# Wide gate and up products for the first two expert pairs, placed between the steps of the gating

## The chip, the cores and the metric

One Trainium2 chip, eight cores, one launch. Each core works through one sequence of the batch (100 query rows of width 512) with its own copy of all weights; nothing passes between the cores. The time is the device time of the slowest core, in microseconds. Each core has TensorE (matmuls, weight loads beside them), VectorE (DVE), ScalarE (ACT), GpSimd (POOL) and SyncE (SP), whose queue here issues nearly all DMAs.

## The reference, cut to what matters

Two gated blocks run one after the other; the last step of the second is a mixture of eight experts in which each expert chooses its rows:

```python
x = x + tanh(g_xattn[0]) * xattn0(layernorm(x), ctx)
x = x + tanh(g_ffn[0]) * ffn0(layernorm(x))
x = x + tanh(g_xattn[1]) * xattn1(layernorm(x), ctx)
x = x + tanh(g_ffn[1]) * ffn1(layernorm(x))

def ffn1(x):                                   # x (8, 100, 512); E = 8; I = 2048
    logits = einsum('bsd,ed->bse', x, gate_w)
    affinity = transpose(softmax(logits, -1), (0, 2, 1))
    gating, idx = top_k(affinity, k)           # k = 100 // 8 * 2 = 24 rows of each expert
    x_in = x[bidx, idx]                        # (8, 8, 24, 512)
    h = silu(x_in @ w_gate[e].T) * (x_in @ w_up[e].T)
    x_e = h @ w_down[e].T
    return zeros_like(x).at[bidx, idx].add(gating[..., None] * x_e)
```

## The kernel before

`trunk_stage` does everything up to the last residual of the second attention; `mixture_stage` does `ffn1`. Only `mixture_stage` is touched.

**The weights.** The three matrices of each expert are cut into 1 MB pieces: four gate, four up and four down pieces for each of eight experts, 96 in all. A pair is the gate and the up piece of the same 512 inner columns, so there are 32 pairs, and pairs 0 to 3 belong to expert 0. `ORDER` lists the pieces as they are used: gate 0, up 0, gate 1, up 1, gate 2, up 2, down 0, gate 3, up 3, down 1 and so on. They go through a ring of 22 slots in SBUF. The first 19 pieces are loaded during `trunk_stage`, numbers 19, 20 and 21 at the start of `mixture_stage`, and each later piece n is issued by SP after a wait for `w_used` to reach n - 21, that is once the matmuls on piece n - 22 are over (L1080 to L1082). SP issues them in order. Pieces are numbered from 0 here.

**The gating.** TensorE, DVE and ACT hand each other short steps: the rows are normalised (`xs`) and turned (`xT`); four matmuls give the logits (L1114); softmax gives `aff`; it is turned (L1117); DVE finds the 24 largest of each expert in three rounds (L1264 to L1268); the mask is turned back (L1119); a matmul with a triangle of ones counts ranks (L1122); DVE compares ranks with slot numbers and gets the one-hot `hot` (L1275). A matmul of `xs` with `hot` gathers the chosen rows of every expert into `xe` (L1126, copied out at L1217 and L1278). DVE scales `hot` by `aff` into `gated` (L1282), which eight transposes and a copy make into `scatter` (L1134, L1219).

**The expert loop.** `product` (L1142) multiplies 24 chosen rows with a piece: four matmuls with a stationary operand of 32 columns each, whose results go to four groups of 32 partitions of one PSUM bank. These are four partial sums over quarters of the contraction. ACT copies the gate product out (L1225), DVE the up product (L1289). `turn` (L1165) turns a pair's products with 8 matmuls against `both`, a 128 x 24 matrix that also adds the four partial sums. Then follow silu (L1231), the product of both halves (L1295) and, two pairs later, the down piece. An f32 matmul shows as two MATMUL records.

The order on each engine is the order of the code. Before the change no piece is used until the gather is done and copied out.

Of the kernel before, what the change touches and what calls it, by code (L numbers as in the profile page):

```python
# [14 lines left out]
P = 128  # L15
NCORES = 8
NQ, D, NK = 100, 512, 722
# [7 lines left out]
BANK = 512  # L25
INNER = 2048
PIECE = 2048
NE = 8
CAP = NQ // NE * 2
# [11 lines left out]
NPAIRS = NE * PAIRS  # L41
DOWN_LAG = 2
LAST_DOWNS = 2 * DOWN_LAG
ORDER = []
for pair in range(NPAIRS):
    ORDER += [("gate", pair), ("up", pair)]
# [990 lines left out]
def mixture_stage(nc, S, A, out):  # L1037

    with ExitStack() as ctx:
# [6 lines left out]
        xs, xT = values[:, 0:D], values[:, D:D + DC * NQ].rearrange("p (c q) -> p c q", c=DC)  # L1046
        keys = S.KT1[:].rearrange("p c k -> p (c k)")
        parts = keys[:, 0:4 * BANK].rearrange("p (n b) -> p n b", n=4)
        y_parts = values[:, 2 * D:4 * D].rearrange("p (n d) -> p n d", n=2)
        gated = values[:, 4 * D:4 * D + NE * 4 * ST].rearrange("p (e a s) -> p e a s", e=NE, a=4)  # L1050
        xe = sb("xe", [P, DC, NE, ST])
# [5 lines left out]
        hot = sb("hot", [P, NE, CAP])  # L1057
        scatter = keys[:, 4 * BANK:4 * BANK + NE * NQ].rearrange("p (e q) -> p e q", e=NE)
        both = sb("both", [P, CAP])
        sg = sb("sg", [P, 2, 4 * CAP])  # L1060
        gu = ps("gu", [P, 3, BANK])
# [11 lines left out]
        with nc.Block() as block:  # L1073
# [30 lines left out]
            @block.tensor  # L1104
            def _(pe):

                pe.wait_ge(xs_ready, 1)
                for c in range(DC):
                    last = nc.tensor.transpose(rb[:, c * NQ:(c + 1) * NQ], xs[0:NQ, c * P:(c + 1) * P], S.ident[0:NQ, 0:NQ])  # L1109
                last.then_inc(xT_mm, 1)  # L1110
                pe.wait_ge(xT_ready, 1)
                pe.wait_ge(gw_in, 16)
                for c in range(DC):
                    last = nc.tensor.matmul(yb[0:NQ, 0:NE], xT[:, c, :], gwT[:, c, :], start=(c == 0), stop=(c == DC - 1))  # L1114
                last.then_inc(logit_mm, 1)
                pe.wait_ge(aff_ready, 1)
                nc.tensor.transpose(rb[0:NE, 0:NQ], aff[0:NQ, :], S.ident[0:NQ, 0:NQ]).then_inc(affT_mm, 1)  # L1117
                pe.wait_ge(mask_ready, 1)
                nc.tensor.transpose(yb[0:NQ, 0:NE], maskT[:], S.ident[0:NE, 0:NE]).then_inc(mask_mm, 1)  # L1119
                pe.wait_ge(mask_out, 1)  # L1120
                pe.wait_ge(pool_own, 3)
                nc.tensor.matmul(rb[0:NQ, 0:NE], upto[0:NQ, :], mask[0:NQ, :], start=True, stop=True).then_inc(rank_mm, 1)  # L1122

                pe.wait_ge(hot_ready, 1)
                for c in range(DC):
                    last = nc.tensor.matmul(gu[:, c // 2, (c % 2) * NE * CAP:(c % 2 + 1) * NE * CAP], xs[0:NQ, c * P:(c + 1) * P],  # L1126
                                            hot[0:NQ].rearrange("q e s -> q (e s)"), start=True, stop=True)
                    if c % 2 == 1:
                        last.then_inc(gather_mm, 1)

                def scatter_rows():
                    pe.wait_ge(gated_ready, 1)
                    for e in range(NE):
                        last = nc.tensor.transpose(fb[:, e // 4, (e % 4) * NQ:(e % 4 + 1) * NQ], gated[0:NQ, e].rearrange("q a s -> q (a s)"), S.ident[0:NQ, 0:NQ])  # L1134
                    last.then_inc(scat_mm, 1)

                def product(n, bank, operand, start, stop):

                    pe.wait_ge(*S.expert_piece_in(n))
                    w = S.expert_place(n)  # L1140
                    for t in range(4):
                        last = nc.tensor.matmul(bank[t * ST:(t + 1) * ST, :], operand(t), w[:, t * BANK:(t + 1) * BANK], start=start, stop=stop)  # L1142
                    last.then_inc(w_used, 1)

                def gate_or_up(n):
                    matrix, p = ORDER[n]
                    g = 2 * p + (matrix == "up")
                    if g >= 3:
                        if (g - 3) % 2:
                            pe.wait_ge(up_out, (g - 3) // 2 + 1)  # L1150
                        else:
                            pe.wait_ge(gate_out, (g - 3) // 2 + 1)
                    product(n, gu[:, g % 3, :], lambda t: xe[:, t, p // PAIRS, :], True, True)

                def turn(p):

                    pe.wait_ge(gate_out, p + 1)
                    if p >= 2:
                        pe.wait_ge(h_ready, p - 1)
                    for k in range(2):  # L1160
                        if k == 1:
                            pe.wait_ge(up_out, p + 1)
                        for t in range(4):
                            at = (4 * k + t) * CAP
                            last = nc.tensor.matmul(fb[:, p % 2, at:at + CAP], parts[:, 2 * (p % 2) + k, t * P:(t + 1) * P], both[:], start=True, stop=True)  # L1165
                    last.then_inc(turn_mm, 1)

                def down(n):
                    p = ORDER[n][1]
                    e, k = p // PAIRS, p % PAIRS  # L1170
                    if k == 0 and e >= 2:
                        pe.wait_ge(y_out, e - 1)
                    pe.wait_ge(h_ready, p + 1)
                    product(n, y_banks[e % 2], lambda t: hT[:, p % HT, t, :], k == 0, k == PAIRS - 1)
                    if k == 0 and 1 <= e < NE - 1:
                        combine(e - 1)

                def combine(e):
                    pe.wait_ge(y_out, e + 1)
                    nc.tensor.matmul(ob[0:NQ, :], scatter[:, e, :], y_parts[:, e % 2, :], start=(e == 0), stop=(e == NE - 1)).then_inc(comb_mm, 1)  # L1180

                pe.wait_ge(xe_low, 1)
                pe.wait_ge(xe_up, 1)
                pe.wait_ge(zeros_done, 3)
                for n, (matrix, p) in enumerate(ORDER):
                    if matrix == "down":
                        down(n)
                        if p == NPAIRS - LAST_DOWNS:
                            turn(NPAIRS - 1)
                    else:  # L1190
                        gate_or_up(n)
                        if (matrix, p) == ("up", 0):
                            scatter_rows()
                        if (matrix, p) == ("gate", NPAIRS - 1):
                            combine(NE - 2)
                        if matrix == "gate" and p >= 1:
                            if p == 1:
                                pe.wait_ge(scat_out, 1)
                                pe.wait_ge(pool_own, 6)
                            turn(p - 1)  # L1200
                combine(NE - 1)

            @block.scalar
            def _(act):
# [8 lines left out]
                act.wait_ge(top_ready, 1)  # L1213
                nc.scalar.activation(exps[0:NQ, :], yb[0:NQ, 0:NE], ACT.Exp, bias=neg_top[0:NQ, :], accum_out=total[0:NQ, :]).then_inc(exp_done, 1)
                table_of(ACT.Silu)
                act.wait_ge(gather_mm, 1)
                nc.scalar.copy(xe[:, 0:2, :, 0:CAP], gu[:, 0, 0:2 * NE * CAP].rearrange("p (c e s) -> p c e s", c=2, e=NE)).then_inc(xe_low, 1)  # L1217
                act.wait_ge(scat_mm, 1)
                nc.scalar.copy(scatter.rearrange("s (h e) q -> s h (e q)", h=2), fb[:, :, 0:4 * NQ]).then_inc(scat_out, 1)  # L1219

                def gate_leaves(n, p):
                    act.wait_ge(w_used, n + 1)
                    if p >= 2:
                        act.wait_ge(turn_mm, p - 1)
                    nc.scalar.copy(parts[:, 2 * (p % 2), :], gu[:, 2 * p % 3, :]).then_inc(gate_out, 1)  # L1225

                def silu(p):
                    act.wait_ge(turn_mm, p + 1)
# [9 lines left out]

                for n, (matrix, p) in enumerate(ORDER):

                    if matrix == "gate":
                        gate_leaves(n, p)
                    if matrix == "up" and p >= 1:
                        silu(p - 1)
                    if matrix == "down" and p == NPAIRS - LAST_DOWNS:
                        silu(NPAIRS - 1)
                    if matrix == "down" and p % PAIRS == PAIRS - 1:
                        y_sums(p // PAIRS)

            @block.vector  # L1250
            def _(dve):
# [23 lines left out]
                nc.vector.tensor_tensor(hot[0:NQ], rank[0:NQ, :].unsqueeze(2).broadcast_to([NQ, NE, CAP]),  # L1275
                                        slot[0:NQ, :].unsqueeze(1).broadcast_to([NQ, NE, CAP]), ALU.is_equal).then_inc(hot_ready, 1)
                dve.wait_ge(gather_mm, 2)
                nc.vector.tensor_copy(xe[:, 2:4, :, 0:CAP], gu[:, 1, 0:2 * NE * CAP].rearrange("p (c e s) -> p c e s", c=2, e=NE)).then_inc(xe_up, 1)  # L1278
                dve.wait_ge(hot_ready, 1)
                dve.wait_ge(zeros_done, 3)  # L1280
                for k in range(4):
# [3 lines left out]
                def up_leaves(n, p):  # L1285
                    dve.wait_ge(w_used, n + 1)
                    if p >= 2:
                        dve.wait_ge(turn_mm, p - 1)
                    nc.vector.tensor_copy(parts[:, 2 * (p % 2) + 1, :], gu[:, (2 * p + 1) % 3, :]).then_inc(up_out, 1)  # L1289

                def hidden(p):
                    dve.wait_ge(silu_done, p + 1)
# [140 lines left out]
```

## Time and profile before

| | us |
|---|---|
| median of 2 runs | 499.96 (498.58 and 501.34) |
| the profiled execution's own time | 497.06 |
| its span, slowest core (core 7) | 495.4 |
| spans of cores 0 to 7 | 487.4, 493.2, 486.0, 494.5, 494.5, 490.4, 494.5, 495.4 |

The profiled execution took 1.7 us more than the span of its slowest core, and 2.9 us less than the median. Times inside the kernel are counted from the start of the span of core 7, unless another core is named. On that core TensorE is busy for 390.9 us (79% of the span), DVE for 150.5, ACT for 159.3, POOL for 26.1; the DMA queue of the weights fills 75.7% of the sixteen DMA engines' span.

In the rows below, a timeline row gives start, duration, engine, line, operation, output <- inputs, shapes and count, and in brackets the idle time before it and what ended it. A window row gives the stretch, its length, busy time and instruction count of PE, PEld (weight loads), DVE, ACT and POOL, the granted TensorE clock (1.00 is 2.4 GHz, 0.50 is 1.2 GHz), the busy share of the DMA engines and what they moved in GB/s.

### The profile page before, as it was taken

What the parts mean: (1) busy time and instruction counts of PE and PEld (TensorE: products, weight loads), DVE (VectorE), ACT (ScalarE), POOL (GpSimd) and SP (SyncE); (2) the same over time, 40 slices, a digit from 0 to 9 for tenths busy, and PEclk for the clock granted to TensorE, in tenths of its full rate; (3) what the DMA queues carried; (4) which work ended last, traced back from release to release, by engine and by line L of the source; (5) the groups of instructions that cost most, each with busy time, mean ns of one, the idle gap of its engine ahead of it and who ended that gap; (6) DMA issues with size and microseconds to landing.
All of it is one profiled execution on the core that took longest, in us unless ns stands there. A gap on an engine that the chain in (4) does not pass through costs nothing.

```text
span 495.4 us, 7515 instructions; the slowest of 8 cores (486.0 to 495.4 us)
## 1 busy us (share of the span) xinstructions
PE 390.9 (79%) x3188; PEld 233.2 (47%) x3188; DVE 150.5 (30%) x275; ACT 159.3 (32%) x252; POOL 26.1 (5%) x42
## 2 busy tenths in 40 slices
PE   2917997999799775695599999858776879779693
PEld 2916553888566522573355454325323325324440
DVE  2430787235746397213412112101010100010010
ACT  3336285677753377343221221101100101101110
POOL 1011142000202300002000000000000000000000
PEclk9977996799989955598589999987596777575786
DMA  7895247443994997000779999999999999999991
GB/s 183 262 302 218 85 171 255 165 124 97 319 319 159 310 320 260 3 3 9 249 226 315 338 337 336 339 337 338 319 341 329 343 336 343 340 329 339 333 341 40
DMA packets 19725, 125.20 MB, mean 253 GB/s; under 512 B 3108, under 2 KB 3236, under 8 KB 4972
## 3 DMA queue, kind: packets, MB, share of 16 engines
q1 hardware_dynamic: 19692, 124.72, 75.7%
q8 instruction: 25, 0.41, 0.3%
q14 instruction: 8, 0.07, 0.0%
HBM read 124.51 MB, written 0.20 MB: 252 GB/s over the span
## 4 chain that ended last, share of the span: by engine, by line
DMA 34%; PE 15%; DVE 1%; ACT 1%; issue 1%; SPq 0%
DMA ring<-in_moe_gate 20%; DMA ring<-in_moe_down 7%; DMA ring<-in_moe_up 7%; PE moe_gu L1142 6%; PE moe_fb L1165 5%; PE moe_rb L1142 1%; PE moe_yb L1142 1%; PE moe_gu L1126 1%; PE moe_ob L1180 1%; SPq L1378 0%; PE moe_fb L1134 0%; PE moe_yb L1114 0%; DVE work L1267 0%; PE moe_rb L1109 0%; ACT KT L1219 0%
## 5 line engine op out<-in xcount | busy, mean ns | idle before, releaser
L1142 PE MATMUL moe_gu<-ring,xe 128*32 128x512 f32 x512 | 82.5, 726 | 17.1 <-DMA ring<-in_moe_gate 15.2
L1165 PEld LDWEIGHTS moe_fb<-both,KT 128*128 128x128 f32 x512 | 71.0, 222 | 33.1 <-issue 31.8
L1289 DVE COPY KT<-moe_gu 128x512 f32<-128x512 f32 x32 | 22.1, 692 | 204.3 <-PE moe_gu L1142 204.3
L1165 PE MATMUL moe_fb<-both,KT 128*128 128x24 f32 x512 | 74.3, 296 | 0.3 <-ACT KT L1225 0.3
L1225 ACT COPY KT<-moe_gu 128x512 f32<-128x512 f32 x32 | 18.7, 586 | 120.1 <-PE moe_gu L1142 120.1
L500 PE MATMUL trunk_big<-w,ctxT 128*128 128x512 f32 (+1 forms) x144 | 41.2, 434 | 0.0
L1142 PEld LDWEIGHTS moe_gu<-ring,xe 128*32 128x32 f32 x512 | 12.9, 118 | 51.0 <-issue 45.5
L1142 PE MATMUL moe_rb<-ring,hT 128*32 128x512 f32 x128 | 21.9, 761 | 14.9 <-DMA ring<-in_moe_down 14.9
L500 PEld LDWEIGHTS trunk_big<-w,ctxT 128*128 128x128 f32 (+1 forms) x144 | 27.3, 197 | 11.8 <-issue 5.7
L1142 PE MATMUL moe_yb<-ring,hT 128*32 128x512 f32 x128 | 21.9, 764 | 8.7 <-DMA ring<-in_moe_down 8.7
L1231 ACT ACTIVATE sg<-moe_fb 128x96 f32<-128x96 f32 x32 | 8.0, 251 | 56.5 <-PE moe_fb L1165 56.5
L704 ACT ACTIVATE tern<-ring,neg_round 128x2048 fp8e4<-128x2048 f32 x12 | 24.0, 1997 | 6.0 <-DVE ring L849 6.0
L524 PE MATMUL trunk_big<-ctxT,w 128*128 128x362 f32 x96 | 18.1, 354 | 9.1 <-ACT ctxT L671 9.1
L471 POOL TENSOR_TENSOR V<-V,bias_v 128x512 f32<-128x512 f32 (+1 forms) x12 | 18.6, 1547 | 118.6 <-ACT V L695 118.6
L249 ACT ACTIVATE work<-trunk_big 128x1200 f32<-128x1200 f32 x16 | 18.7, 1170 | 18.7 <-PE trunk_big L241 18.7
L637 PE MATMUL trunk_big<-KT,QM 32*100 32x361 f32 x64 | 17.2, 713 | 6.2 <-ACT work L800 6.2
L524 PEld LDWEIGHTS trunk_big<-ctxT,w 128*128 128x128 f32 x96 | 17.8, 210 | 9.1 <-issue 9.1
L497 PE MATMUL trunk_big<-ctxT,w 128*128 128x362 f32 (+1 forms) x96 | 19.8, 359 | 0.0
L700 ACT ACTIVATE tern<-ring 128x2048 fp8e4<-128x2048 f32 x9 | 17.2, 1907 | 7.6 <-DMA ring<-in_ffn 7.6
L274 DVE RECIPROCAL rden<-trunk_big 128x100 f32<-128x100 f32 x8 | 6.3, 782 | 41.2 <-PE trunk_big L266 41.2
L497 PEld LDWEIGHTS trunk_big<-ctxT,w 128*128 128x128 f32 x96 | 17.2, 206 | 0.9 <-issue 0.2
L1142 PEld LDWEIGHTS moe_rb<-ring,hT 128*32 128x32 f32 x128 | 3.8, 123 | 28.6 <-issue 26.0
(190 smaller groups left out, 423.8 us busy)
## 6 DMA issues: line engine op xcount, KB each, us to landing
ring<-in_moe_gate SPq DMA_DIRECT2D x32, 1024.0 KB, 32.7
ring<-in_moe_up SPq DMA_DIRECT2D x32, 1024.0 KB, 32.7
ring<-in_moe_down SPq DMA_DIRECT2D x32, 1024.0 KB, 33.3
ring<-in_ffn SPq DMA_DIRECT2D x12, 1024.0 KB, 8.4
ring<-in_kv SPq DMA_DIRECT2D x3, 1024.0 KB, 14.7
ring<-in_wq SPq DMA_DIRECT2D x2, 1024.0 KB, 11.4
ring<-in_wo SPq DMA_DIRECT2D x2, 1024.0 KB, 12.5
ring<-in_ctx SPq DMA_DIRECT2D x4, 361.0 KB, 8.5
```

Of the source, the lines that this page charges most:

```text
L249: self.nc.scalar.activation(self.S.ET[:, n % 2].rearrange("p g t q -> p g (t q)"), self.banks[:, :, 0:CHUNKS * NQ], ACT.Exp).then_inc(self ...
L471: nc.gpsimd.tensor_tensor(values, values, S.bias_v[0:SIZES[j], :], ALU.add).then_inc(v_ready, 1)
L497: last = nc.tensor.matmul(bank[:, 0:cols.stop - cols.start], w[:, sw, i * D + o * P:i * D + (o + 1) * P], ctxT[:, sc, i, cols], start=star ...
L500: last = nc.tensor.matmul(bank[0:SIZES[g], :], ctxT[:, sc, i, g * P:g * P + SIZES[g]], w[:, sw, i * D:(i + 1) * D], start=start, stop=stop)
L524: last = nc.tensor.matmul(unit_bank(u)[:, 0:cols.stop - cols.start], W[0][:, sw, i * D + o * P:i * D + (o + 1) * P], ctxT[:, sc, i, cols], ...
L637: last = nc.tensor.matmul(pair_banks(i)[0:NQ, 2 * k + half, 0:KHALF], S.QM[r:r + DH, c, 0, :], KT1[r:r + DH, c, half * KHALF:(half + 1) * ...
L700: nc.scalar.activation(tern[:, n, k, :], piece("f", 4 * n + k), ACT.Abs, accum_out=S.abs_part[:, n, k:k + 1], saturate=False).then_inc(abs ...
L704: nc.scalar.activation(tern[:, n, k, :], piece("f", 4 * n + k), ACT.Sign, bias=S.neg_round[:], saturate=False).then_inc(tern_ready, 1)
L1142: last = nc.tensor.matmul(bank[t * ST:(t + 1) * ST, :], operand(t), w[:, t * BANK:(t + 1) * BANK], start=start, stop=stop)
L1165: last = nc.tensor.matmul(fb[:, p % 2, at:at + CAP], parts[:, 2 * (p % 2) + k, t * P:(t + 1) * P], both[:], start=True, stop=True)
L1225: nc.scalar.copy(parts[:, 2 * (p % 2), :], gu[:, 2 * p % 3, :]).then_inc(gate_out, 1)
L1289: nc.vector.tensor_copy(parts[:, 2 * (p % 2) + 1, :], gu[:, (2 * p + 1) % 3, :]).then_inc(up_out, 1)
```

## The change

The gate and up products of pairs 0 and 1 (pieces 0 to 3) are computed for all 100 rows, straight from `xT`, before or while it is decided which rows expert 0 takes. Each is four matmuls ("slices") that accumulate in one bank, with 100 stationary columns and 512 moving columns. Two slices of piece 0 stand ahead of the turning of `aff`, two more and the first of piece 1 ahead of the turning of the mask, one ahead of the rank matmul, two ahead of the gather; all of piece 2 comes behind the gather, then `scatter_rows` and `turn(0)`, then all of piece 3. `turn(0)` and `turn(1)` multiply by `hot` of expert 0 in place of `both`, and so choose the 24 rows. The gather writes to `fb` in place of `gu`, so `scatter_rows`, which uses `fb` too, waits for the copies to `xe`. The copy of the first gate product stands ahead of ACT's copy to `xe`, and copies of these products cover 100 partitions.

```diff
+FULL_PAIRS = 2
...
+                def full_slices(n, slices):
+                    matrix, p = ORDER[n]
+                    g = 2 * p + (matrix == "up")
+                    if slices[0] == 0:
+                        if g == 3:
+                            pe.wait_ge(gate_out, 1)
+                        pe.wait_ge(*S.expert_piece_in(n))
+                    w = S.expert_place(n)
+                    for t in slices:
+                        last = nc.tensor.matmul(gu[0:NQ, g % 3, :], xT[:, t, :], w[:, t * BANK:(t + 1) * BANK], start=(t == 0), stop=(t == 3))
+                    if slices[-1] == 3:
+                        last.then_inc(w_used, 1)
+
+                full_slices(0, (0, 1))
                 pe.wait_ge(aff_ready, 1)
                 nc.tensor.transpose(rb[0:NE, 0:NQ], aff[0:NQ, :], ...).then_inc(affT_mm, 1)
+                full_slices(0, (2, 3))
+                full_slices(1, (0,))
                 pe.wait_ge(mask_ready, 1)
                 nc.tensor.transpose(yb[0:NQ, 0:NE], maskT[:], ...).then_inc(mask_mm, 1)
+                full_slices(1, (1,))
...
+                full_slices(1, (2, 3))
                 pe.wait_ge(hot_ready, 1)
                 for c in range(DC):
-                    last = nc.tensor.matmul(gu[:, c // 2, ...], xs[0:NQ, c * P:(c + 1) * P],
+                    last = nc.tensor.matmul(fb[:, c // 2, ...], xs[0:NQ, c * P:(c + 1) * P],
...
                 def scatter_rows():
+                    pe.wait_ge(xe_low, 1)
+                    pe.wait_ge(xe_up, 1)
                     pe.wait_ge(gated_ready, 1)
...
+                    rows, chosen = (slice(0, NQ), hot[0:NQ, 0, :]) if p < FULL_PAIRS else (slice(0, P), both[:])
...
-                            last = nc.tensor.matmul(fb[:, p % 2, at:at + CAP], parts[:, 2 * (p % 2) + k, t * P:(t + 1) * P], both[:], ...)
+                            last = nc.tensor.matmul(fb[:, p % 2, at:at + CAP], parts[rows, 2 * (p % 2) + k, t * P:(t + 1) * P], chosen, ...)
...
                 for n, (matrix, p) in enumerate(ORDER):
+                    if n < 2 * FULL_PAIRS:
+                        if n >= 2:
+                            full_slices(n, range(4))
+                        if matrix == "gate" and p == 1:
+                            scatter_rows()
+                            pe.wait_ge(scat_out, 1)
+                            turn(0)
+                        continue
...
             # ScalarE
+                gate_leaves(0, 0)
                 act.wait_ge(gather_mm, 1)
-                nc.scalar.copy(xe[:, 0:2, :, 0:CAP], gu[:, 0, ...]).then_inc(xe_low, 1)
+                nc.scalar.copy(xe[:, 0:2, :, 0:CAP], fb[:, 0, ...]).then_inc(xe_low, 1)
```

## Rows read from the trace of the kernel before

**Rows 1.** The page, span in 40 equal slices: DMA share and GB/s.
```profile
DMA  7895247443994997000779999999999999999991
GB/s 183 262 302 218 85 171 255 165 124 97 319 319 159 310 320 260 3 3 9 249 226 315 338 337 336 339 337 338 319 341 329 343 336 343 340 329 339 333 341 40
```
**Rows 2.** Windows of core 7 (columns explained above).
```profile
231.00:248.64 17.64, 8.43 (x36) 5.78 (x40) 6.81 (x27) 4.50 (x9) 2.69 (x9) 0.52 0.59 180
248.64:261.00 12.36, 12.07 (x92) 6.31 (x88) 2.40 (x5) 2.92 (x6) 0.00 (x0) 0.85 0.80 250
261.00:271.00 10.00, 10.00 (x90) 5.22 (x82) 1.70 (x4) 1.68 (x5) 0.00 (x0) 1.00 0.99 312
271.00:311.00 40.00, 40.00 (x333) 21.40 (x333) 6.82 (x16) 8.45 (x19) 0.00 (x0) 1.00 1.00 338
311.00:471.00 160.00, 122.62 (x702) 56.60 (x705) 14.47 (x34) 17.16 (x39) 0.00 (x0) 0.73 0.99 336
471.00:484.00 13.00, 11.15 (x75) 5.10 (x74) 1.96 (x5) 1.34 (x4) 0.00 (x0) 0.88 0.93 331
```
**Rows 3.** The chain that ended last, its late part (start, duration, what).
```profile
299.40 33.27 DMA ring<-in_moe_gate
...
452.75 33.73 DMA ring<-in_moe_down
...
486.62 1.64 PE moe_rb L1142 x8
```
**Rows 4.** Timeline of SP's queue: issues of pieces 19, 22, 23, 24, 25.
```profile
232.56 0.42 SPq L1378 DMA_DIRECT2D ring<-in_moe_gate  x1
...
248.64 0.33 SPq L1378 DMA_DIRECT2D ring<-in_moe_gate  x1
250.34 0.33 SPq L1378 DMA_DIRECT2D ring<-in_moe_up  x1
253.10 0.33 SPq L1378 DMA_DIRECT2D ring<-in_moe_down  x1
256.31 0.33 SPq L1378 DMA_DIRECT2D ring<-in_moe_gate  x1
```
**Rows 5.** Timeline of core 7, gating to the first turning of products.
```profile
238.57 0.33 PE L1117 MATMUL moe_rb<-ident,aff 100*8 100x100 f32 x1 [1.11 <-DVE aff L1261]
...
241.37 0.25 PE L1119 MATMUL moe_yb<-ident,maskT 8*100 8x8 f32 x1 [2.48 <-DVE maskT L1268]
...
243.03 2.93 PE L1126 MATMUL moe_gu<-hot,V 100*128 100x192 f32 x8 [0.65 <-DVE hot L1275]
...
246.47 1.15 DVE L1282 TENSOR_TENSOR V<-hot,aff 100x192 f32<-100x192 f32 x4
...
246.66 3.64 PE L1142 MATMUL moe_gu<-ring,xe 128*32 128x512 f32 x16 [0.70 <-issue]
...
250.22 1.59 PE L1134 MATMUL moe_fb<-ident,V 100*128 100x100 f32 x8
...
251.86 0.83 ACT L1219 COPY KT<-moe_fb 128x800 f32<-128x800 f32 x1 [6.66 <-PE moe_fb L1134]
...
253.31 1.94 PE L1165 MATMUL moe_fb<-both,KT 128*128 128x24 f32 x16 [0.29 <-ACT KT L1225]
```
**Rows 6.** Timeline of core 7: one wide f32 matmul of the trunk.
```profile
227.40 1.10 PE L282 MATMUL trunk_big<-ring,xn 128*100 128x512 f32 x2
```
**Rows 7.** Chain from 240 us on, packed pieces at 2.4 GHz.
```profile
259.00 0.99 PE moe_gu L1142 x8
260.00 0.86 PE moe_yb L1142 x8
```
**Rows 8.** Windows of cores 1, 3 and 6 from the issue of piece 22.
```profile
250.80:263.16 12.36, 11.86 (x100) 6.13 (x92) 2.40 (x5) 3.19 (x7) 0.00 (x0) 0.97 0.91 304
251.70:264.06 12.36, 12.01 (x92) 6.31 (x88) 2.39 (x5) 2.89 (x6) 0.00 (x0) 0.86 0.92 279
248.10:260.46 12.36, 12.18 (x92) 6.31 (x88) 2.40 (x5) 2.99 (x6) 0.00 (x0) 0.85 0.88 280
```

More of the change, by code:

```diff
@@ L1122, in _ @@
                 nc.tensor.matmul(rb[0:NQ, 0:NE], upto[0:NQ, :], mask[0:NQ, :], start=True, stop=True).then_inc(rank_mm, 1)
+                full_slices(1, (2, 3))
                 pe.wait_ge(hot_ready, 1)
                 for c in range(DC):
-                    last = nc.tensor.matmul(gu[:, c // 2, (c % 2) * NE * CAP:(c % 2 + 1) * NE * CAP], xs[0:NQ, c * P:(c + 1) * P],
+                    last = nc.tensor.matmul(fb[:, c // 2, (c % 2) * NE * CAP:(c % 2 + 1) * NE * CAP], xs[0:NQ, c * P:(c + 1) * P],
                                             hot[0:NQ].rearrange("q e s -> q (e s)"), start=True, stop=True)
@@ L1164, in turn @@
                             at = (4 * k + t) * CAP
-                            last = nc.tensor.matmul(fb[:, p % 2, at:at + CAP], parts[:, 2 * (p % 2) + k, t * P:(t + 1) * P], both[:], start=True, stop=True)
+                            last = nc.tensor.matmul(fb[:, p % 2, at:at + CAP], parts[rows, 2 * (p % 2) + k, t * P:(t + 1) * P], chosen, start=True, stop=True)
                     last.then_inc(turn_mm, 1)
@@ L1180, in combine @@
                     nc.tensor.matmul(ob[0:NQ, :], scatter[:, e, :], y_parts[:, e % 2, :], start=(e == 0), stop=(e == NE - 1)).then_inc(comb_mm, 1)
-                pe.wait_ge(xe_low, 1)
-                pe.wait_ge(xe_up, 1)
                 pe.wait_ge(zeros_done, 3)
                 for n, (matrix, p) in enumerate(ORDER):
+                    if n < 2 * FULL_PAIRS:
[6 more added lines that the diff above has]
+                        continue
                     if matrix == "down":
@@ L1191, in _ @@
                         gate_or_up(n)
-                        if (matrix, p) == ("up", 0):
-                            scatter_rows()
                         if (matrix, p) == ("gate", NPAIRS - 1):
@@ L1196, in _ @@
                         if matrix == "gate" and p >= 1:
-                            if p == 1:
-                                pe.wait_ge(scat_out, 1)
+                            if p == FULL_PAIRS + 1:
                                 pe.wait_ge(pool_own, 6)
@@ L1215, in _ @@
                 table_of(ACT.Silu)
[L1216 to L1219, printed above, removed]
                 def gate_leaves(n, p):
@@ L1224, in gate_leaves @@
                         act.wait_ge(turn_mm, p - 1)
-                    nc.scalar.copy(parts[:, 2 * (p % 2), :], gu[:, 2 * p % 3, :]).then_inc(gate_out, 1)
+                    rows = slice(0, NQ if p < FULL_PAIRS else P)
+                    nc.scalar.copy(parts[rows, 2 * (p % 2), :], gu[rows, 2 * p % 3, :]).then_inc(gate_out, 1)
+                gate_leaves(0, 0)
+                act.wait_ge(gather_mm, 1)
+                nc.scalar.copy(xe[:, 0:2, :, 0:CAP], fb[:, 0, 0:2 * NE * CAP].rearrange("p (c e s) -> p c e s", c=2, e=NE)).then_inc(xe_low, 1)
+                act.wait_ge(scat_mm, 1)
+                nc.scalar.copy(scatter.rearrange("s (h e) q -> s h (e q)", h=2), fb[:, :, 0:4 * NQ]).then_inc(scat_out, 1)
                 def silu(p):
@@ L1239, in _ @@
                 for n, (matrix, p) in enumerate(ORDER):
-                    if matrix == "gate":
+                    if matrix == "gate" and n > 0:
                         gate_leaves(n, p)
@@ L1277, in _ @@
                 dve.wait_ge(gather_mm, 2)
-                nc.vector.tensor_copy(xe[:, 2:4, :, 0:CAP], gu[:, 1, 0:2 * NE * CAP].rearrange("p (c e s) -> p c e s", c=2, e=NE)).then_inc(xe_up, 1)
+                nc.vector.tensor_copy(xe[:, 2:4, :, 0:CAP], fb[:, 1, 0:2 * NE * CAP].rearrange("p (c e s) -> p c e s", c=2, e=NE)).then_inc(xe_up, 1)
                 dve.wait_ge(hot_ready, 1)
@@ L1288, in up_leaves @@
                         dve.wait_ge(turn_mm, p - 1)
-                    nc.vector.tensor_copy(parts[:, 2 * (p % 2) + 1, :], gu[:, (2 * p + 1) % 3, :]).then_inc(up_out, 1)
+                    rows = slice(0, NQ if p < FULL_PAIRS else P)
+                    nc.vector.tensor_copy(parts[rows, 2 * (p % 2) + 1, :], gu[rows, (2 * p + 1) % 3, :]).then_inc(up_out, 1)
                 def hidden(p):
```

## The prediction

> **What bounds the kernel now.** I read the page's row of DMA load over the span first. The reader is to see that the DMA engines have nothing to do around the middle (3, 3 and 9 GB/s) and are full from slice 22 to the end, at about 335 GB/s [rows 1]. The late part of the chain of waits says what that means: it is made of transfers of expert pieces, each of some 33 us from issue to landing, up to 452.75 + 33.73 = 486.48 us, and then only the last down product and what closes the kernel [rows 3]. So the end is set by when the stream of pieces starts again after the gap, and by the bytes that follow.
>
> The windows give the sizes. Between 231 and 248.64 the core moves 180 GB/s x 17.64 us = 3.18 MB: pieces 19, 20 and 21, of 1024 KB (1.05 MB) each. The next issue is that of piece 22 at 248.64, when TensorE has used piece 0 [rows 4]. In the 12.36 us from there the DMA engines are busy for a share of 0.80, so the first 2.2 to 2.5 us of them pass before anything moves; I take 2.2 us from issue to first byte. After 261 the share is 0.99 or more until 471, and the steady rate is 338 GB/s (271 to 311) and 336 (311 to 471) [rows 2]: 3.12 us per piece. Pieces 19 to 21 begin 2.2 us after 232.56 and keep the engines busy for 0.59 x 17.64 = 10.4 us, so they end at about 245.2; the stream starts again at about 250.8. The gap is 5.6 us, and that is all that an earlier release of slots can win.
>
> TensorE is no bound here in spite of its 79%. From 261 to 311 it is busy all the time, but its granted clock is then 1.00, and it works through a packed piece in 0.86 us [rows 2, 7], far faster than 3.12 us; with the turning and the rest, one piece per 1.5 us. It eats the ring's stock to some time after 311; from there to 471 it is busy for only 122.6 of 160 us, and waits for transfers. A delay of TensorE costs time only if it makes the DMA engines run dry.
>
> **The question is therefore when slots come free.** With t(n) the time at which piece n is issued, the stream cannot end before t(n) + 2.2 us plus 3.12 us for each piece from n on. Before, piece 22 decides: pieces 23, 24 and 25 follow at 250.34, 253.10 and 256.31, 1.7, 4.5 and 7.7 us later [rows 4], each sooner than the 3.1, 6.2 and 9.4 us which the pieces ahead of it need.
>
> **What a wide slice costs.** A wide f32 matmul with 100 stationary columns and 512 moving ones stands in the trunk: 1.10 us for one alone at the clock of 2.4 GHz [rows 6]. Four slices back to back hide fill and weight load: a packed piece streams the same 512 columns twice, its four matmuls side by side, and takes 0.86 us [rows 7]. So a slice takes between 0.86 and 1.10 us. I take 0.86, since the gather, eight records of 192 columns with full-width weight loads, takes 2.93 us at 1.2 GHz, near enough to what its columns alone take [rows 5]. At 1.2 GHz two packed pieces take 3.64 us [rows 5], so a slice takes 1.71. A wide piece is 4 x 0.86 = 3.44 us at the higher clock, 2.58 more than a packed one; four pieces make 10.3 us more.
>
> **What the clock does.** It stands at 1.2 GHz when the gating begins (0.52 over the window to 248.64). In core 7 it is at 0.85 on average over 248.64 to 261, so 0.30 x 12.36 = 3.7 us of that ran at 1.2 GHz and it rose at about 252.3, 5.7 us after the products began at 246.66 [rows 2, 5]. Cores 3 and 6 agree; core 1 has 0.97, so it rose 0.7 us after that issue, some 2.7 us after its products began [rows 8]. The wide slices begin at 238.57 - 1.11 = 237.46, when the logits are done [rows 5]. Those two bounds put the rise at 240.2 to 243.2; I take 242.0, nearer to the majority's.
>
> **The sum for core 7.** Two slices at 1.2 GHz: 240.9. Turning `aff`, 2.3 us late: 241.05. Two slices and the first of piece 1, the first half-way at the lower clock: piece 0 is done at 243.25, the slice at 244.1. An issue follows the end by 248.64 - (246.66 + 1.71) = 0.27 us, so piece 22 is issued at **243.5**. The 2.80 us from the turning of `aff` to that of the mask [rows 5] end at 243.7, under these slices. Turning the mask, one slice, the rank matmul: 245.2. Two slices: 246.9, piece 23 at **247.2**. The hot matrix, about 1.2 us behind the rank matmul, is ready by then. The gather takes half of 2.93, 248.3. All of piece 2: 251.75, piece 24 at **252.0**. Copying `xe` and making `gated`, which took from 245.96 to 247.62, end at 250.0 and hide behind piece 2. The eight transposes take half of 1.59 us, ACT's copy 0.83 and its hand-over 0.15 [rows 5]; nothing on TensorE covers this copy: 253.55. `turn(0)` 1.94 us: 255.5, about what it was (253.31 + 1.94). Piece 3: 258.9, and piece 25 at **259.1**, 2.8 us later than before. From here TensorE goes on as before with that lag.
>
> The rest costs nothing. ACT's early copy of the first gate product (under 1 us) is done by 244.4, before the gather ends; copies on 100 partitions stream the same 512 columns; turning by `hot` has as many matmuls as by `both`; the two waits moved into `scatter_rows` are met at 249, and piece 2 covers them until 251.75. Without that cover they would cost the 1.7 us from gather to `gated`. SP has nothing behind its waits but further pieces.
>
> **What the stream makes of it.** Pieces 22 to 24 come 5.1, 3.1 and 1.1 us earlier. Each is fetched alone and the engines run dry between them. Piece 25 now decides: its first byte moves at 259.1 + 2.2 = 261.3. By then three pieces have moved, 3.15 MB. Before, core 7 had moved 250 x 12.36 = 3.09 MB by 261.0, or 3.18 by 261.3 [rows 2]: 0.03 MB more, worth 0.1 us. Cores 3 and 6 had moved 279 and 280 GB/s x 12.36 = 3.45 MB in the same stretch [rows 8], 3.54 by the like time, and lose 0.39 MB / 336 = 1.2 us. Then a started-up stream (312 GB/s after 261) is exchanged for one that starts: core 7's start ran at 3.09 MB / 10.16 us = 304, so 10 us lose 0.3 us; at the steady 338 they would win 0.8. Core 7 ends at 495.4 + 0.1 + 0.3 = 495.8, cores 3 and 6 (494.5) at 495.7. So the slowest core is 0.4 us later: 497.06 + 0.4 = 497.5 for a like execution. The profiled execution lies 2.9 us under the median; on its scale that is **500.4 us**, no change. The clock's bounds move it by -0.9 to +0.6, the start of the stream by -1.1; with the two runs' spread of 1.4 either way, this case alone holds 497.0 to 502.4.
>
> **Rivals.** *Faster, the gap shrinks.* If TensorE had the higher clock from the first slice on, 2.3 us of the sum would go, and with a stream at full rate another 1.1: 497.0. To close the gap, piece 25 would have to be issued by 245.2 + 3 x 3.12 - 2.2 = 252.4; then 5.6 us go: 494.8. For it speaks that the DMA engines idle; against it that the slot of piece 3 comes 6.7 us after that, behind 16 slices of at least 0.86 us. Chances 0.13 and 0.05.
>
> *Slower, piece 3 comes later still.* If the clock rises only where it rose before (252.3), 10.3 us more run at half speed: piece 25 comes 5.15 us later and so does the end, 505.5. If slices take 1.10 us, some 13 of them at the higher clock add 3.1 us: 503.5. For it: no row has wide slices spaced by waits. Against: they keep TensorE busier than the steps that they fill. It decides from the point where piece 25 is issued later than about 259; each microsecond beyond is lost whole. Chance 0.18.
>
> *Slower, TensorE becomes the bound.* The added 10.3 us land in the end: 510.3. This is what packing would have it. The Trainium skill ("TensorE: Matmul & The Clock Gate", Part 3: Packing small matmuls) says to put products with few stationary columns side by side in the array so that they run concurrently, and gives a speedup of 3.07 for four tiles; the change does the reverse for four pieces. By that figure a packed piece would take an estimated 3.44 / 3.07 = 1.12 us and the change would add 4 x 2.32 = 9.3 us, 509.3. The rows show 0.86, so the packing is worth even more here. But TensorE idles for most of 237 to 243 and the ring holds stock beyond 311, so a lag of 2.8 us does not reach the end. Chance 0.03.
>
> **How the numbers follow.** The forecast has 0.61, the faster cases 0.18, the slower ones 0.21. The range 496.0 to 505.0 leaves out the closed gap (0.05), the later half of the slower case (0.09) and the bound TensorE (0.03), and holds the rest with the runs' spread. Over 2%, about what a measurement of this kernel can tell from no change, is 10 us: more than the whole gap, so faster by that has 0.02; slower needs the last rival, 0.03; within it 0.95.
>
> **What would show it.** In the changed profile: pieces 22 to 25 issued 5.1, 3.1 and 1.1 us earlier and 2.8 later against the logits; the clock at 2.4 GHz within 6 us of the first slice; DMA load with two or three short holes between 245 and 261 in place of one of 5.6 us; then the same full stream of pieces. The forecast is wrong if piece 25 is issued before 257 or after 262, if the wide slices take over 1 us at the higher clock, or if TensorE waits for no transfer before 330.

## The result and the profile after

The changed kernel takes 501.82 us (median of 28 runs) against 498.58 us (27 runs of the kernel before, same chip). The ratio is 1.0061, 95% interval 1.0043 to 1.0079: 3.0 us slower (2.1 to 3.9), well clear of noise but under 2%. The medians are over all runs, the ratio and its interval over those in the chip's faster state alone. The forecast was 500.4 us on a scale of 499.96, 0.4 us slower.

In the profiled execution core 4 is the slowest (span 497.6 us). Since the cores reach the mixture at different times, all comparisons below count from the issue of piece 19, the first of `mixture_stage`. Here is SP's queue of the changed kernel on core 4: the issues of pieces 19 to 26.

```profile
231.82 0.42 SPq L1408 DMA_DIRECT2D ring<-in_moe_gate  x1
232.30 0.42 SPq L1408 DMA_DIRECT2D ring<-in_moe_up  x1
232.77 0.43 SPq L1408 DMA_DIRECT2D ring<-in_moe_down  x1
242.56 0.33 SPq L1408 DMA_DIRECT2D ring<-in_moe_gate  x1
246.49 0.33 SPq L1408 DMA_DIRECT2D ring<-in_moe_up  x1
251.23 0.33 SPq L1408 DMA_DIRECT2D ring<-in_moe_down  x1
260.00 0.33 SPq L1408 DMA_DIRECT2D ring<-in_moe_gate  x1
261.02 0.33 SPq L1408 DMA_DIRECT2D ring<-in_moe_up  x1
```

| us after the issue of piece 19 | 22 | 23 | 24 | 25 |
|---|---|---|---|---|
| before, core 7 [rows 4] | 16.1 | 17.8 | 20.5 | 23.7 |
| forecast | 10.9 | 14.6 | 19.4 | 26.5 |
| measured, core 4 | 10.7 | 14.7 | 19.4 | 28.2 |

Three of the four slots come free when the forecast said, to 0.2 us. The fourth is 1.6 us later than forecast (28.18 against 26.54 before rounding). On the other seven cores it comes at 28.2 to 28.5 us.

TensorE's timeline on the same core, from the second half of the gating on, shows where. L1128 are the wide slices, L1157 the scatter transposes, L1189 the turning:

```profile
240.25 3.14 PE L1128 MATMUL moe_gu<-ring,V 128*100 128x512 f32 x6
243.32 0.22 PE L1138 MATMUL moe_yb<-ident,maskT 8*100 8x8 f32 x1
...
244.52 1.94 PE L1128 MATMUL moe_gu<-ring,V 128*100 128x512 f32 x4
246.30 1.47 PE L1147 MATMUL moe_fb<-hot,V 100*128 100x192 f32 x8
247.60 3.60 PE L1128 MATMUL moe_gu<-ring,V 128*100 128x512 f32 x8
251.04 0.85 PE L1157 MATMUL moe_fb<-ident,V 100*128 100x100 f32 x8
252.81 1.97 PE L1189 MATMUL moe_fb<-hot,KT 100*128 100x24 f32 x16 [0.92 <-ACT KT L1254]
254.61 5.35 PE L1128 MATMUL moe_gu<-ring,V 128*100 128x512 f32 x8
```

Pieces 2 and 3 are the same eight records. Piece 2 takes 3.60 us, piece 3 5.35 us. Windows of that core over the stretch (columns as ahead of the prediction):

```profile
253.00:254.00 1.00, 1.00 (x11) 1.00 (x10) 0.00 (x0) 0.24 (x1) 0.00 (x0) 1.00 0.52 147
254.00:255.00 1.00, 1.00 (x8) 0.92 (x8) 0.00 (x0) 0.19 (x1) 0.00 (x0) 0.85 0.94 360
255.00:256.00 1.00, 1.00 (x2) 0.29 (x1) 0.00 (x0) 0.06 (x1) 0.00 (x0) 0.50 1.00 418
256.00:257.00 1.00, 1.00 (x2) 0.29 (x1) 0.00 (x0) 0.00 (x0) 0.00 (x0) 0.50 0.32 131
257.00:258.00 1.00, 1.00 (x2) 0.29 (x1) 0.00 (x0) 0.00 (x0) 0.00 (x0) 0.50 0.00 0
258.00:259.00 1.00, 1.00 (x4) 0.43 (x3) 0.00 (x0) 0.00 (x0) 0.00 (x0) 0.94 0.00 0
259.00:260.00 1.00, 1.00 (x7) 0.22 (x9) 0.00 (x0) 0.00 (x0) 0.00 (x0) 1.00 0.00 0
260.00:261.00 1.00, 1.00 (x9) 0.16 (x9) 0.85 (x2) 0.00 (x0) 0.00 (x0) 1.00 0.00 0
261.00:262.00 1.00, 1.00 (x10) 1.00 (x10) 0.00 (x0) 0.59 (x1) 0.00 (x0) 1.00 0.00 0
262.00:263.00 1.00, 1.00 (x12) 0.91 (x15) 0.00 (x0) 0.11 (x1) 0.00 (x0) 1.00 0.83 229
```

The granted clock went back to 1.2 GHz at the start of a dense wide piece (at about 254.7 us), for about 3.4 us, and cost half of that. The drop came right behind the stretch in which TensorE waited 0.92 us for ACT's copy and then ran sixteen matmuls of 24 columns. All eight cores show it. By the last two columns the DMA engines have nothing to move from about 256.4 to 262.2: piece 24 is in, and piece 25, asked for at 260.00, has not begun to move. The holes ahead of it are short; this one is about as long as the old gap of 5.6 us, and comes later. From then on the stream is what it was [rows 2], and the chain ends on the last down piece as before [rows 3]:

```profile
275.60:315.60 40.00, 40.00 (x333) 21.40 (x333) 6.81 (x16) 7.87 (x18) 0.00 (x0) 1.00 0.99 337
315.60:475.60 160.00, 128.68 (x707) 57.76 (x706) 15.33 (x36) 17.41 (x40) 0.00 (x0) 0.69 1.00 336
```
```profile
454.62 32.90 DMA ring<-in_moe_down
...
487.66 1.97 PE moe_rb L1165 x8
```

### The profile page after: what moved, and what is told of

Its sections match the earlier page's. It is cut to its first block, busy times and chain, and to the rows that moved or that the text cites. A ratio compares the mean times of both kernels' runs of the same rounds, so it can differ in the third digit from the quotient of the medians.

```text
span 497.6 us, 7515 instructions; the slowest of 8 cores (493.7 to 497.6 us)
## 1 busy us (share of the span) xinstructions
PE 405.2 (81%) x3188; PEld 238.7 (48%) x3188; DVE 150.1 (30%) x275; ACT 159.4 (32%) x252; POOL 26.2 (5%) x42
## 4 chain that ended last, share of the span: by engine, by line
DMA 33%; PE 17%; SPq 1%; DVE 1%; ACT 0%; issue 0%
DMA ring<-in_moe_gate 27%; DMA ring<-in_moe_down 7%; PE moe_gu L1165 5%; PE moe_fb L1189 5%; PE moe_gu L1128 4%; PE moe_rb L1165 1%; SPq L1408 1%; PE moe_yb L1165 1%; PE moe_ob L1204 1%; PE moe_yb L1115 0%; PE moe_fb L1147 0%; PE moe_rb L1110 0%; ACT KT L1254 0%; DVE x L1336 0%; DVE norm_small L142 0%
## 5 line engine op out<-in xcount | busy, mean ns | idle before, releaser
L1165 PE MATMUL moe_gu<-ring,xe 128*32 128x512 f32 x480 | 78.4, 732 | 16.6 <-DMA ring<-in_moe_gate 16.3
L1319 DVE COPY KT<-moe_gu 128x512 f32<-128x512 f32 (+1 forms) x32 | 22.1, 691 | 204.4 <-PE moe_gu L1165 194.4
L1189 PEld LDWEIGHTS moe_fb<-both,KT 128*128 128x128 f32 x480 | 68.7, 228 | 30.9 <-issue 30.4
L1189 PE MATMUL moe_fb<-both,KT 128*128 128x24 f32 x480 | 71.7, 301 | 0.0
L1248 ACT COPY KT<-moe_gu 128x512 f32<-128x512 f32 (+1 forms) x32 | 18.8, 586 | 123.7 <-PE moe_gu L1165 120.0
L1165 PEld LDWEIGHTS moe_gu<-ring,xe 128*32 128x32 f32 x480 | 11.9, 119 | 49.2 <-issue 46.4
L501 PEld LDWEIGHTS trunk_big<-w,ctxT 128*128 128x128 f32 (+1 forms) x144 | 27.6, 199 | 11.9 <-issue 5.7
L250 ACT ACTIVATE work<-trunk_big 128x1200 f32<-128x1200 f32 x16 | 18.7, 1171 | 19.3 <-PE trunk_big L242 19.3
L1128 PE MATMUL moe_gu<-ring,V 128*100 128x512 f32 x32 | 18.8, 731 | 0.0
```

The source lines that it names most:

```text
L250: self.nc.scalar.activation(self.S.ET[:, n % 2].rearrange("p g t q -> p g (t q)"), self.banks[:, :, 0:CHUNKS * NQ], ACT.Exp).then_inc(self ...
L501: last = nc.tensor.matmul(bank[0:SIZES[g], :], ctxT[:, sc, i, g * P:g * P + SIZES[g]], w[:, sw, i * D:(i + 1) * D], start=start, stop=stop)
L1128: last = nc.tensor.matmul(gu[0:NQ, g % 3, :], xT[:, t, :], w[:, t * BANK:(t + 1) * BANK], start=(t == 0), stop=(t == 3))
L1189: last = nc.tensor.matmul(fb[:, p % 2, at:at + CAP], parts[rows, 2 * (p % 2) + k, t * P:(t + 1) * P], chosen, start=True, stop=True)
L1248: nc.scalar.copy(parts[rows, 2 * (p % 2), :], gu[rows, 2 * p % 3, :]).then_inc(gate_out, 1)
L1319: nc.vector.tensor_copy(parts[rows, 2 * (p % 2) + 1, :], gu[rows, (2 * p + 1) % 3, :]).then_inc(up_out, 1)
```

## The experiments

The theory: the end hangs on the stream of pieces, the stream on when slots come free, and piece 3's slot is late. Define the start of the stream as the largest of t(n) - 3.12 x (n - 22) us over the pieces n from 22 on, with t(n) the issue of piece n after that of piece 19. It is 16.1 before the change, set by piece 22, and 28.2 - 9.4 = 18.8 after it, set by piece 25: 2.7 us later, beside 3.0 measured. The rivals: the extra matmul work itself, the lone fetches of pieces 22 to 24, or an accident of one execution. Each kernel below was timed beside the kernel before on one of two other chips: the filler, `scatter_ahead`, `one_pair` and `one_pair_late_scatter` on the first (before: 494.7 us), the rest on the second (494.8 us).

**The changed kernel again (`after_again`), on the second of these chips.**

> The changed kernel once more, on the chip of the other three. Its ratio to before lies at 1.004 to 1.008, the clock falls inside piece 3 as in its first profile, and piece 25 is issued 28.3 us after piece 19. If the fall of the clock was an accident of one execution, piece 25 comes at 26.6 and the ratio at 1.001 to 1.004.

Ratio 1.0051 (1.0029 to 1.0073). On seven cores the clock falls at the start of piece 3, which again takes 5.35 us, and piece 25 comes at 28.2 to 28.6 us. On core 5 it falls already in the turning (2.43 us in place of 1.97), piece 3 takes 6.58 us, and piece 25 comes at 29.3. The fall is no accident of one execution; its place shifts a little.

**Pieces held back (`held_pieces`): the kernel before, with only the issue of pieces 22 to 24 delayed.**

```diff
                 for n in range(NSLOT, NPIECES):
-                    sp.wait_ge(w_used, n - NSLOT + 1)
+                    sp.wait_ge(w_used, max(n - NSLOT + 1, 4))
```

> The kernel before, but SP issues pieces 22, 23 and 24 only when the slot of piece 3 is free too, together with piece 25. Nothing else differs. Theory that the stream of pieces sets the end and that every early fetch counts by its bytes: the stream starts at 23.7 in place of 16.1 us after piece 19 and the kernel is 6.5 to 7.6 us slower, ratio 1.013 to 1.0155. Rival that only the release of piece 25 counts, and not what was fetched before it: 1.000 to 1.003.

Ratio 1.0153 (1.0122 to 1.0183), 7.6 us slower. TensorE's code is untouched; pieces 22 to 25 are now issued together, 22.6 to 25.5 us after piece 19. Piece 22 comes at 23.7 to 23.8 us on six cores and at 22.6 and 22.7 on cores 1 and 2. SP's queue on core 2, the slowest, pieces 19 and 22 to 25:

```profile
235.39 0.43 SPq L1378 DMA_DIRECT2D ring<-in_moe_gate  x1
...
258.13 0.33 SPq L1378 DMA_DIRECT2D ring<-in_moe_gate  x1
258.50 0.43 SPq L1378 DMA_DIRECT2D ring<-in_moe_up  x1
258.98 0.44 SPq L1378 DMA_DIRECT2D ring<-in_moe_down  x1
259.85 1.51 SPq L1378 DMA_DIRECT2D ring<-in_moe_gate  x1
```

The stream starts 6.6 us later on core 2 and 7.6 on most, and the end moves by as much, within its interval. That a piece fetched early counts by its bytes is shown by this too: the kernel before issues piece 25 at 23.7 us, at most 1.8 us sooner than here, and is 7.6 us faster for the three pieces that it already had.

**A filler (`filler`): one more wide slice in the wait for ACT's copy.**

```diff
                             scatter_rows()
+                            pe.wait_ge(gate_out, 1)
+                            pe.wait_ge(*S.expert_piece_in(3))
+                            nc.tensor.matmul(gu[0:NQ, 0, :], xT[:, 0, :], S.expert_place(3)[:, 0:BANK], start=True, stop=True)
                             pe.wait_ge(scat_out, 1)
                             turn(0)
```

> As the changed kernel, with one more wide slice (its result is written over) in the wait for ACT's copy of the scatter rows. Theory that idling in that wait makes the clock fall: the clock stays at 2.4 GHz, piece 3 takes 3.5 us in place of 5.35, piece 25 is issued 1.8 to 1.9 us earlier (26.5 us after piece 19), ratio to before 1.002 to 1.003. Rival that the sixteen narrow turning matmuls make it fall: the clock falls as in the changed kernel, 28.3 us after piece 19, ratio 1.006.

TensorE's timeline and windows of core 1, the slowest, over the filler (L1215), the turning and piece 3:

```profile
254.19 0.85 PE L1157 MATMUL moe_fb<-ident,V 100*128 100x100 f32 x8
254.88 1.02 PE L1215 MATMUL moe_gu<-ring,V 128*100 128x512 f32 x2
255.96 1.97 PE L1189 MATMUL moe_fb<-hot,KT 100*128 100x24 f32 x16
257.76 3.66 PE L1128 MATMUL moe_gu<-ring,V 128*100 128x512 f32 x8
```
```profile
254.19:257.76 3.57, 3.52 (x27) 2.66 (x26) 0.00 (x0) 1.31 (x2) 0.00 (x0) 1.00 0.77 259
257.76:261.35 3.59, 3.59 (x10) 1.24 (x10) 0.00 (x0) 0.25 (x1) 0.00 (x0) 1.00 0.22 91
```

The turning is the same, only the wait is filled, and the clock stays at 2.4 GHz on all eight cores. Piece 3 takes 3.66 us, and piece 25 comes at 26.5 to 26.7 us, as expected. With the wait filled by a wide slice this drop is gone; whether it is the missing wait or the added work that holds the clock, the run does not separate. The ratio is 1.0047 (1.0025 to 1.0070), where 1.002 to 1.003 was expected; its interval overlaps the changed kernel's, so the timing alone does not separate the two. In single profiles of both kernels, each on its own chip, the last piece lands 250.0 us after the issue of piece 19 with the filler and 251.9 without (chain of waits, slowest cores), 1.9 us apart:

```profile
453.36 31.46 DMA ring<-in_moe_down
```
```profile
455.04 32.40 DMA ring<-in_moe_down
```

The first is of the filler (piece 19 issued at 234.84), the second of the changed kernel again (235.57).

**Scatter ahead of piece 3 (`scatter_ahead`): the copy covered, the slot released before the turning.**

```diff
                         if matrix == "gate" and p == 1:
                             scatter_rows()
+                        if matrix == "up" and p == 1:
                             pe.wait_ge(scat_out, 1)
                             turn(0)
```

> As the changed kernel, but the scatter transposes stand ahead of piece 3 and the first turning behind it, so that piece 3 covers ACT's copy. In the changed kernel the granted clock fell to 1.2 GHz inside piece 3 on all eight cores, after the wait for that copy and the narrow turning matmuls, and piece 25 was issued 28.2 to 28.5 us after piece 19 (23.7 before the change). Theory: the late release of piece 3 is what costs the 3.0 us, and the drop of the clock is part of it. Then the clock holds, piece 25 is issued 24.1 us and piece 26 27.0 us after piece 19, and the kernel is 3.5 to 4.3 us faster than the changed one, 0.5 to 1.3 us faster than the one before (ratio 0.997 to 0.999). Rival: TensorE's extra work or the lone fetches of pieces 22 to 24 cost the time: then piece 25 comes earlier but the ratio to before stays at 1.006.

Ratio 0.9981 (0.9957 to 1.0005). Piece 25 comes at 23.0 to 24.0 us, and the clock holds through piece 3 on all cores. SP's queue on core 2, the slowest, pieces 19 and 25:

```profile
240.08 0.43 SPq L1409 DMA_DIRECT2D ring<-in_moe_gate  x1
...
263.63 0.33 SPq L1409 DMA_DIRECT2D ring<-in_moe_gate  x1
```

On core 5 the clock fell later, in the second turning, though the copy is covered there and TensorE did not wait; piece 27 came at 31.6 us, and by the rule that core's stream starts no sooner than before (31.6 - 15.6 = 16.0). With all the wide work still there, the slowdown is gone; the extra matmuls and the lone fetches are not what cost the time.

**Only pair 0 wide, in three orders.** `FULL_PAIRS` is 1, so pieces 2 and 3 are packed products again; the waits for `xe` stand ahead of the loop, and the two steps move behind a packed piece. In `one_pair` both come behind gate 1:

```diff
-                        if n >= 2:
-                            full_slices(n, range(4))
-                        if matrix == "gate" and p == 1:
-                            scatter_rows()
-                            pe.wait_ge(scat_out, 1)
-                            turn(0)
...
+                        if (matrix, p) == ("gate", 1):
+                            scatter_rows()
+                            pe.wait_ge(scat_out, 1)
+                            turn(0)
```

> Only pair 0 is wide; pieces 2 and 3 are packed products of the chosen rows as before the change, scatter and first turning between them. Theory that the release of slots decides: pieces 22 to 25 are issued 11.1, 15.0, 18.1 and 22.8 us after piece 19 (16.1, 17.8, 20.5, 23.7 before), so the stream runs 2.6 us ahead of before at most: 1.5 to 2.6 us faster than before, ratio 0.995 to 0.997. Rival that early lone fetches win nothing: 0.999 to 1.001.

Ratio 0.9954 (0.9913 to 0.9995). Pieces 22 to 25 at 10.8, 14.7, 17.8 and 22.6 us on core 5, the slowest: the expected times to 0.3 us, and a gain within the expected 0.995 to 0.997.

In `one_pair_late_scatter` both come behind up 1 (the condition is `("up", 1)`).

> As one_pair, with scatter and first turning behind piece 3, so that pieces 2 and 3 are released one after the other right after the gather. By the theory pieces 22 to 26 are issued 11.1, 15.0, 18.1, 19.0 and 23.7 us after piece 19, piece 23 or 24 decides and the stream runs 4.2 us ahead of before at most: 2.5 to 4.2 us faster than before, ratio 0.9915 to 0.995, faster than one_pair by 1 to 1.6 us. Rival that the clock falls in the waits: later pieces come up to 2 us later, but have slack, and the ratio stays under 0.997. Rival that the gap of the DMA engines is not what the time hangs on: 1.000.

Ratio 0.9968 (0.9941 to 0.9995): less than expected, a miss, though its interval reaches the expected 0.995. Pieces 24 and 25 came early (17.8 and 18.7 us on the slowest core), but the clock fell on all cores 22.9 to 23.7 us after piece 19, piece 27 came at 29.0 instead of 26.6, and now it decides (29.0 - 15.6 = 13.4).

In `one_pair_between` the packed product of up 1 stands between the scatter and the turning, and so covers ACT's copy (the edit against `one_pair`):

```diff
                         if (matrix, p) == ("gate", 1):
                             scatter_rows()
+                        if (matrix, p) == ("up", 1):
                             pe.wait_ge(scat_out, 1)
                             turn(0)
```

> As one_pair, but the packed piece 3 stands between the scatter transposes and the first turning, so that it covers ACT's copy and its slot comes free ahead of the turning. one_pair_late_scatter had the same aim, but its clock fell after the uncovered copy and piece 27 came at 29.0 us after piece 19. Theory: no uncovered copy, so the clock holds; pieces 22 to 26 are issued 10.8, 14.7, 17.8, 19.8 and 22.8 us after piece 19, and piece 24 decides, 1.4 us ahead of one_pair (where piece 25 at 22.6 decided): ratio to before 0.990 to 0.994. Rival: the clock falls in the first turning too, or the engines' start eats the lead: 0.995 to 0.997 as the two other one-pair kernels.

Ratio 0.9937 (0.9908 to 0.9967): 3.1 us faster than before the change, and the best of these. The ratio lies within the expected 0.990 to 0.994, but not for the expected reason: the clock fell here too, on all eight cores, against the first theory. Core 5, the slowest:

```profile
255.16 1.06 PE L1165 MATMUL moe_gu<-ring,xe 128*32 128x512 f32 x8
256.16 1.97 PE L1189 MATMUL moe_fb<-hot,KT 100*128 100x24 f32 x16
258.05 1.07 PE L1165 MATMUL moe_gu<-ring,xe 128*32 128x512 f32 x8
259.05 3.24 PE L1189 MATMUL moe_fb<-both,KT 128*128 128x24 f32 x16
262.22 1.94 PE L1165 MATMUL moe_gu<-ring,xe 128*32 128x512 f32 x8
```
```profile
255.16:259.05 3.89, 3.89 (x33) 2.18 (x33) 0.95 (x2) 1.56 (x3) 0.00 (x0) 1.00 1.01 320
259.05:262.22 3.17, 3.17 (x21) 3.12 (x17) 0.00 (x0) 0.59 (x1) 0.00 (x0) 0.57 0.99 297
```

TensorE is busy throughout, with two turnings a packed piece apart, and the clock falls in the second. An idle wait is therefore not the only thing that brings it down. But here the slots of pieces 2, 3 and 4 are out already, and the DMA engines are at 1.01 and 0.99.

**A matmul ahead of the gating (`one_pair_warm`): `one_pair_between` with one f32 matmul of 512 columns before the rows are turned.**

```diff
+                pe.wait_ge(*S.expert_piece_in(0))
+                nc.tensor.matmul(gu[:, 2, :], S.ident[:], S.expert_place(0)[:, 0:BANK], start=True, stop=True)
                 pe.wait_ge(xs_ready, 1)
```

> As one_pair_between, with one extra matmul of 512 f32 columns ahead of the turning of the rows, while TensorE waits for them (its result is not used). If what TensorE does there brings the higher clock sooner, the rise comes 2 to 3.4 us earlier than the 9.3 us after piece 19 that the other runs show, piece 22 is issued up to 1.7 us sooner, and the kernel is up to 1.4 us faster than one_pair_between. If the clock rises where it did, the two agree within 0.3 us, piece 22 at 10.8 us.

Ratio 0.9937 (0.9914 to 0.9961), the same. The clock rose 9.3 to 10.0 us after piece 19, as without it (9.2 to 10.1), and piece 22 came at 10.8 to 11.1. One matmul in the gap before does not bring the higher clock forward.

The ledger, on the slowest core of each profile:

| kernel | deciding piece, issued | start of the stream against before | measured |
|---|---|---|---|
| changed | 25 at 28.2 | +2.7 us | +3.0 (2.1 to 3.9) |
| changed, again | 25 at 28.6 | +3.1 | +2.5 (1.4 to 3.6) |
| filler | 25 at 26.6 | +1.1 | +2.3 (1.2 to 3.5) |
| scatter_ahead | 25 at 23.5 | -2.0 | -0.9 (-2.1 to +0.2) |
| one_pair_late_scatter | 27 at 29.0 | -2.7 | -1.6 (-2.9 to -0.2) |
| one_pair | 25 at 22.6 | -2.9 | -2.3 (-4.3 to -0.2) |
| one_pair_between | 27 at 27.6 | -4.1 | -3.1 (-4.6 to -1.6) |
| one_pair_warm | 27 at 27.6 | -4.1 | -3.1 (-4.3 to -1.9) |
| held_pieces | 22 at 22.7 (most cores 23.7) | +6.6 (+7.6) | +7.6 (6.0 to 9.1) |

The rule puts the kernels in the order of their measured middle values, the two timings of the changed kernel apart, though neighbouring intervals overlap. It lies inside every interval but the filler's, where it is 0.1 us below. Still, the filler and the five kernels that gain all end 0.6 to 1.2 us later against the kernel before than it says.

The profiles sharpen this. From the issue of piece 19 to the last instruction, as a mean over the eight cores of one profile each, the first chip's kernels take 258.8 us (filler), 256.5 (`scatter_ahead`), 255.5 (`one_pair`) and 255.4 (`one_pair_late_scatter`), the second chip's 261.2 (changed), 265.3 (`held_pieces`), 254.1 (`one_pair_between`) and 255.5 (`one_pair_warm`). When the start of the stream by the rule, averaged over the same cores, is subtracted, seven of these eight agree within 0.6 us (241.6 to 242.2), the filler and the changed kernel among them; `one_pair_warm` has 243.5. So among themselves these kernels follow the rule, and what is left over shows in the comparison with the kernel before, which has no profile on these chips. What it is stays open.

## Why the prediction was right or wrong

**Right: what bounds the kernel.** The end follows the start of the stream, at full length, with TensorE's code untouched (`held_pieces`), and comes back when the slot is released sooner with all the wide work in place (`scatter_ahead`). TensorE's 10.3 us of added work do not land in the end; the rival that said so is out.

**Right: the sum up to piece 2.** The clock rose 9.2 us after piece 19 (forecast 9.4), a wide slice takes 0.86 us at 2.4 GHz (piece 2 in 3.60 us with fill and drain, forecast 3.44), `gated` hid behind piece 2, and ACT's copy was uncovered: 0.92 us of idle TensorE where the sum had 0.98. The issues of pieces 22 to 24 came out to 0.2 us. Some of this is luck: the time of the rise was picked between two bounds 3 us apart, taken from steps of another kind.

**Wrong: "Piece 3: 258.9".** The step took the higher clock as kept once it was there. It fell at the start of piece 3, which took 5.35 us in place of 3.44, and piece 25 came 1.6 us later than forecast. The uncovered copy was costed at its own length alone; with a wide slice in that wait (the filler) the clock held and the piece took 3.66 us, so leaving it empty cost another 1.7 us. The wait is not the whole condition: the clock held behind the same wait in `one_pair`, and fell without one in `one_pair_between`. The prediction's own bounds for piece 25 (257 to 262 on core 7's scale) were too wide to catch this: 28.2 us is 260.7 there. The rival "piece 3 comes later still" had the right place and the right effect but another reason, a late rise.

**Wrong in size: "worth 0.1 us".** The filler has the schedule of the forecast to 0.1 us (piece 25 at 26.6) and is still 2.3 us slower (1.2 to 3.5), not 0.4. The conversion from slot to end was the mis-sized term. It took the bytes that core 7 had moved, 3.09 MB, which is the least of the cores shown; core 1 of the same execution had moved 304 x 12.36 = 3.76 MB [rows 8], 0.6 MB more than three pieces, worth 1.8 us. The prediction's own simpler rule, 3.12 us per piece from t(n), gives +1.1. With 1.6 us for the late issue that makes +2.7, beside the measured +3.0. That the measured median lies between 496.0 and 505.0 says little for this term, as that range allows more than 4 us either way of the forecast.

**The rivals.** The gap did not shrink: piece 25 would have been needed 20 us after piece 19. `one_pair_between` got a gain of the size that this rival first spoke of (3.1 us), with piece 25 at 19.7 us, but with one wide pair and not by an earlier clock. The 3.07 that the rival "TensorE becomes the bound" takes from the Trainium skill ("TensorE: Matmul & The Clock Gate", Part 3: Packing small matmuls) stands there for four tiles with few contraction rows, not few stationary columns. Here the four products of a packed piece, side by side, took 1.06 us and a lone wide slice 1.02.

## What to carry to other kernels

Where a ring of buffers feeds a stream that sets the end, write down when each slot comes free and subtract the time that the pieces ahead of it take; the largest of these decides, and freeing the first slots earlier wins nothing when a later one slips. Work pulled forward to fill idle time is worth most where it delays no later release: here one wide pair gained 3.1 us in its best order; two wide pairs lost 3.0 in the first order, and in another (`scatter_ahead`) were no slower than the kernel before. A short wait next to narrow matmuls can cost more than its length, as the dense work behind it may run at half the clock.

## What the hardware showed that was not expected

The granted clock fell while TensorE had work: 0.92 us of waiting plus 16 matmuls of 24 columns were followed by some 3.4 us at 1.2 GHz, on all eight cores in the first profile of the changed kernel and on seven in the second, where core 5 fell within the 16 matmuls and stayed low for some 6.8 us. One wide slice in the wait prevented it on all eight. It also fell with TensorE busy throughout, in the second of two turnings 1.07 us apart, on all cores of `one_pair_between` and on core 5 of `scatter_ahead`, yet in `one_pair`, with the same uncovered copy of 0.92 us but two packed pieces between the turnings, it held on all eight. The more general condition was not tried and stays open. And the stream does not run at its steady 336 GB/s at once. Core 4 of the changed kernel, whose stream restarts at 262.2 us, moved 288 GB/s over these ten microseconds:

```profile
265.60:275.60 10.00, 10.00 (x88) 5.86 (x89) 1.70 (x4) 2.26 (x5) 0.00 (x0) 1.00 0.99 288
```

Core 7 of the kernel before moved some 304 GB/s over its first ten (250 x 12.36 / 10.16) and then 312 [rows 2].
